# One transpose per probability tile: high and low halves side by side in a four-deep buffer

## The diff under test

The high and the low part of a tile's probabilities now stand side by side in one buffer, `p_both`, whose low half begins at column w, the tile's width; it is four deep. One transposing DMA of 2n blocks, issued once the low part is made, takes the place of two of n blocks. ScalarE waits, ahead of the high part of tile k, for the transpose of tile k - 4; GpSimd waits only for the high part.

```diff
--- before.py
+++ after.py
@@ -66,6 +66,7 @@
     assert NP == QT
     WQK, WVO = (PIECES.index((w, 0)) for w in ("wqk", "wvo"))
     PT = 4
+    PB = 4

     def z_down(t):

@@ -191,10 +192,8 @@
         v_hi = sb("v_hi", [P, 2, QT, P], F16)
         v_lo = sb("v_lo", [P, 2, QT, P], F16)
         prob = sb("prob", [P, 2, S], F32)
-        p_hi = sb("p_hi", [P, 2, S], F16)
-        p_lo = sb("p_lo", [P, 2, S], F16)
-        pt_hi = sb("pt_hi", [P, PT, QT, P], F16)
-        pt_lo = sb("pt_lo", [P, PT, QT, P], F16)
+        p_both = sb("p_both", [P, PB, 2 * S], F16)
+        pt_both = sb("pt_both", [P, PT, 2 * QT, P], F16)
         z_hi = sb("z_hi", [P, 2, P], F16)
         z_lo = sb("z_lo", [P, 2, P], F16)
         ident32 = sb("ident32", [P, P], F32)
@@ -296,8 +295,7 @@
         out_scale_ready = sem("out_scale_ready")
         p_hi_ready = sem("p_hi_ready")
         p_lo_ready = sem("p_lo_ready")
-        pt_hi_ready = [sem(f"pt_hi_ready{i}") for i in range(PT)]
-        pt_lo_ready = [sem(f"pt_lo_ready{i}") for i in range(PT)]
+        pt_ready = [sem(f"pt_ready{i}") for i in range(PT)]
         pv_done = sem("pv_done")
         z_hi_ready = sem("z_hi_ready")
         z_lo_ready = sem("z_lo_ready")
@@ -357,17 +355,15 @@
             def slot(it, k):
                 kh = k - LAG_HI
                 if exists(it, kh):
-                    pp, pt, n = par(kh), kh % PT, tile_of(kh) + 1
+                    pb, pt, n = kh % PB, kh % PT, tile_of(kh) + 1
                     made, used = (tiles(it, i) if isinstance(it, int) else sp.to_reg(tiles(it, i))
                                   for i in (kh, kh - PT))
-                    for src, dst, ready, read in ((p_hi, pt_hi, p_hi_ready, pt_hi_ready), (p_lo, pt_lo, p_lo_ready, pt_lo_ready)):
-
-
-                        sp.wait_ge(consts_ready, CONSTS)
-                        sp.wait_ge(ready, made)
-                        if exists(it, kh - PT):
-                            sp.wait_ge(pv_done, used)
-                        sp.dma_start_transpose(dst[:, pt, 0:n, :], src[:, pp, 0:n * P]).then_inc(read[pt], 16)
+                    sp.wait_ge(consts_ready, CONSTS)
+                    sp.wait_ge(p_lo_ready, made)
+                    if exists(it, kh - PT):
+                        sp.wait_ge(pv_done, used)
+                    sp.dma_start_transpose(pt_both[:, pt, 0:2 * n, :],
+                                           p_both[:, pb, 0:2 * n * P]).then_inc(pt_ready[pt], 16)
                 if k % QT == WVO + 2 and k < SLOTS and not (isinstance(it, int) and 2 * it + k // QT + 2 >= H):
                     sp.wait_ge(piece_full, pieces(it, k, WVO))
                     load_weights(it * 2 + (k // QT + 2))
@@ -407,10 +403,8 @@
             def slot(it, k):
                 if exists(it, k):
                     w, pp = (tile_of(k) + 1) * P, par(k)
-                    if exists(it, k - 2):
-                        pool.wait_ge(pt_lo_ready[(k - 2) % PT], transposed(it, k - 2))
                     pool.wait_ge(p_hi_ready, tiles(it, k))
-                    nc.gpsimd.tensor_tensor(out=p_lo[:, pp, 0:w], in0=prob[:, pp, 0:w], in1=p_hi[:, pp, 0:w],
+                    nc.gpsimd.tensor_tensor(out=p_both[:, k % PB, w:2 * w], in0=prob[:, pp, 0:w], in1=p_both[:, k % PB, 0:w],
                                             op=ALU.subtract).then_inc(p_lo_ready, 1)
                 if isinstance(it, int) and it == PAIRS - 1:
                     residual(k - (SLOTS - QT) - LN2_LAG - 1)
@@ -520,8 +514,7 @@
                     return
                 hp, pt, n = hpar(k), k % PT, tile_of(k) + 1
                 if part == 0:
-                    pe.wait_ge(pt_hi_ready[pt], transposed(it, k))
-                    pe.wait_ge(pt_lo_ready[pt], transposed(it, k))
+                    pe.wait_ge(pt_ready[pt], transposed(it, k))
                     if k % QT == 0:
                         pe.wait_ge(piece_hi_done, pieces_rounded(it, k - QT, NP - 1))
                         pe.wait_ge(piece_lo_done, pieces(it, k - QT, NP - 1))
@@ -529,9 +522,9 @@
                         pe.wait_ge(z_hi_ready, tiles(it, k - 1))
                         pe.wait_ge(z_lo_ready, tiles(it, k - 1))
                 for b in (range(0, n // 2), range(n // 2, n))[part]:
-                    mm(z_ps[:, 0:P], v_hi[:, hp, b, :], pt_hi[:, pt, b, :], start=(b == 0), stop=False)
-                    mm(z_ps[:, 0:P], v_hi[:, hp, b, :], pt_lo[:, pt, b, :], start=False, stop=False)
-                    last = mm(z_ps[:, 0:P], v_lo[:, hp, b, :], pt_hi[:, pt, b, :], start=False, stop=(b == n - 1))
+                    mm(z_ps[:, 0:P], v_hi[:, hp, b, :], pt_both[:, pt, b, :], start=(b == 0), stop=False)
+                    mm(z_ps[:, 0:P], v_hi[:, hp, b, :], pt_both[:, pt, n + b, :], start=False, stop=False)
+                    last = mm(z_ps[:, 0:P], v_lo[:, hp, b, :], pt_both[:, pt, b, :], start=False, stop=(b == n - 1))
                 if part == 1:
                     last.then_inc(pv_done, 1)

@@ -707,9 +700,9 @@
                 if exists(it, k):
                     w, pp = (tile_of(k) + 1) * P, par(k)
                     act.wait_ge(exp_done, tiles(it, k))
-                    if exists(it, k - 2):
-                        act.wait_ge(pt_hi_ready[(k - 2) % PT], transposed(it, k - 2))
-                    nc.scalar.copy(p_hi[:, pp, 0:w], prob[:, pp, 0:w]).then_inc(p_hi_ready, 1)
+                    if exists(it, k - PB):
+                        act.wait_ge(pt_ready[(k - PB) % PT], transposed(it, k - PB))
+                    nc.scalar.copy(p_both[:, k % PB, 0:w], prob[:, pp, 0:w]).then_inc(p_hi_ready, 1)

             def exponentials(it, k):
                 if exists(it, k):
```

## The computation

```python
def _L0_attn_ref(x, W_K, W_Q, W_V, W_O):
    k = jnp.einsum('ihd,bpd->biph', W_K, x)
    q = jnp.einsum('ihd,bpd->biph', W_Q, x)
    v = jnp.einsum('ihd,bpd->biph', W_V, x)
    scores = jnp.einsum('biph,biqh->biqp', k, q)
    mask = jnp.tril(jnp.ones((pos, pos), dtype=x.dtype))
    masked = scores * mask - jnp.float32(10000000000.0) * (1.0 - mask)
    attn = jax.nn.softmax(masked / jnp.sqrt(jnp.float32(d_head)), axis=-1)
    z = jnp.einsum('biqp,biph->biqh', attn, v)
    z_flat = jnp.transpose(z, (0, 2, 1, 3)).reshape(b, pos, -1)
    return jnp.einsum('df,bqf->bqd', W_O, z_flat)

def _L0_ffn_ref(x, factors, bias):
    mixed = jnp.einsum('btd,rde->bte', x, factors)
    return mixed / math.sqrt(rank) + bias

x = x + _L0_attn_ref(_layernorm(x, axis=-1), W_K, W_Q, W_V, W_O)
x = x + _L0_ffn_ref(_layernorm(x, axis=-1), factors, bias)
```

## Where the time went without the edit

| | before |
|---|---|
| median of 3, us | 1228.4 |
| profiled execution, us | 1223.6 |
| its span, us | 1221.8 |
| TensorE matmul busy | 1142.8 us (94%) |
| VectorE busy | 935.0 us (77%) |
| ScalarE busy | 751.6 us (62%) |
| GpSimd busy | 598.5 us (49%) |
| queue of SyncE, share of the 16 DMA engines | 74.8% |
| chain that ended last, TensorE's share | 85% |
| mean granted clock of TensorE | 0.982 |

### Profiler output for the unedited kernel

How to read it: one execution, slowest core, us unless ns; L and a number is a source line. 1 busy time by engine, 2 the same in 40 slices (tenths; PEclk the granted TensorE clock), 3 DMA queues, 4 the chain that set the end, 5 groups by cost and what they waited for, 6 DMA issues and landing times.

```text
span 1221.8 us, 33572 instructions
## 1 busy us (share of the span) xinstructions
PE 1142.8 (94%) x12104; PEld 846.5 (69%) x12104; DVE 935.0 (77%) x2584; ACT 751.6 (62%) x1068; POOL 598.5 (49%) x307
## 2 busy tenths in 40 slices
PE   5699998999989999899999999899998999999787
PEld 4367776686767767677776867577775777777565
DVE  6577877687867878678786877678786787877796
ACT  3366766576656666567665666566665666666653
POOL 1354555454544545445454454455544454555454
PEclk8899999999999999999999999999999999999999
DMA  5168778787788868787787877888688887877854
GB/s 171 28 106 149 140 137 140 124 133 136 144 119 138 139 130 137 118 140 139 140 137 125 133 129 146 118 141 140 127 146 111 148 141 135 139 130 128 134 111 107
DMA packets 591497, 159.82 MB, mean 131 GB/s; under 512 B 574816, under 2 KB 591328, under 8 KB 591328
## 3 DMA queue, kind: packets, MB, share of 16 engines
q1 hardware_dynamic: 591328, 157.49, 74.8%
HBM read 12.71 MB, written 2.10 MB: 12 GB/s over the span
## 4 chain that ended last, share of the span: by engine, by line
PE 85%; DVE 5%; issue 3%; ACT 3%; POOL 2%; DMA 1%; SPq 0%; ACTq 0%; DVEq 0%; POOLq 0%
PE m_ps L450 13%; PE z_ps L532 9%; PE s_ps L584 9%; PE s_ps L585 9%; PE s_ps L586 9%; PE z_ps L533 9%; PE z_ps L534 9%; PE m_ps L459 7%; PE o_ps L602 2%; PE o_ps L603 2%; PE o_ps L604 2%; ACT prob L721 2%; POOL p_lo L413 1%; PE s_ps L590 1%; PE m_ps L442 1%
## 5 line engine op out<-in xcount | busy, mean ns | idle before, releaser
L413 POOL TENSOR_TENSOR p_lo<-prob,p_hi 128x1280 f16<-128x1280 f32 (+15 forms) x256 | 573.3, 2254 | 577.5 <-ACT p_hi L712 351.0
L532 PE MATMUL z_ps<-pt_hi,v_hi 128*128 128x128 f16 x2176 | 393.9, 220 | 21.0 <-issue 12.6
L721 ACT ACTIVATE prob<-s_ps,exp_bias,c_score 128x1280 f32<-128x1280 f32 (+15 forms) x256 | 322.7, 1261 | 137.6 <-POOL p_lo L413 117.1
L533 PE MATMUL z_ps<-pt_lo,v_hi 128*128 128x128 f16 x2176 | 393.8, 220 | 0.0
L534 PE MATMUL z_ps<-pt_hi,v_lo 128*128 128x128 f16 x2176 | 393.6, 220 | 0.0
L712 ACT CAST p_hi<-prob 128x1280 f16<-128x1280 f32 (+15 forms) x256 | 279.9, 1093 | 19.9 <-DMA pt_hi<-p_hi 18.4
L584 PE MATMUL s_ps<-k_hi,q_hi 128*128 128x512 f16 (+3 forms) x640 | 222.5, 348 | 23.5 <-issue 19.8
L532 PEld LDWEIGHTS z_ps<-pt_hi,v_hi 128*128 128x128 f16 x2176 | 214.6, 99 | 42.1 <-issue 26.8
L533 PEld LDWEIGHTS z_ps<-pt_lo,v_hi 128*128 128x128 f16 x2176 | 214.3, 99 | 17.1 <-issue 2.1
L585 PE MATMUL s_ps<-k_lo,q_hi 128*128 128x512 f16 (+3 forms) x640 | 222.4, 347 | 0.0
L586 PE MATMUL s_ps<-k_hi,q_lo 128*128 128x512 f16 (+3 forms) x640 | 219.8, 347 | 0.0
(11 more groups left out here) (138 smaller groups left out, 1798.4 us busy)
## 6 DMA issues: line engine op xcount, KB each, us to landing
pt_hi<-p_hi SPq DMA_TRANSPOSE x256, 3.6
pt_lo<-p_lo SPq DMA_TRANSPOSE x256, 3.7
acc<-in_L_attn_x SPq DMA_DIRECT2D x4, 512.0 KB, 6.8
w_raw<-in_L_attn_W_Q SPq DMA_DIRECT2D x16, 128.0 KB, 2.1
w_raw<-in_L_attn_W_K SPq DMA_DIRECT2D x16, 128.0 KB, 2.2
w_raw<-in_L_attn_W_V SPq DMA_DIRECT2D x16, 128.0 KB, 2.3
w_raw<-in_L_attn_W_O SPq DMA_DIRECT2D x16, 128.0 KB, 2.5
f_raw<-in_L_ffn_factors SPq DMA_DIRECT2D x1, 2048.0 KB, 12.3
```

Source lines behind the costliest of these rows:

```text
L413: nc.gpsimd.tensor_tensor(out=p_lo[:, pp, 0:w], in0=prob[:, pp, 0:w], in1=p_hi[:, pp, 0:w], op=ALU.subtract).then_inc(p_lo_ready, 1)
L532: mm(z_ps[:, 0:P], v_hi[:, hp, b, :], pt_hi[:, pt, b, :], start=(b == 0), stop=False)
L533: mm(z_ps[:, 0:P], v_hi[:, hp, b, :], pt_lo[:, pt, b, :], start=False, stop=False)
L721: nc.scalar.activation(prob[:, pp, 0:w], s_ps[:, :, :].rearrange("p b n -> p (b n)")[:, b0 * BANK:b0 * BANK + w], ACT.Exp, bias=exp_bias[: ...
```

## A guess before measuring

TensorE was taken to bound the steady part. From 1228.4 us, 12.6 us of waits ahead of the values were subtracted and 1 us for the start and end added, giving 1217 us, range 1210 to 1231.

## Measured

New time over old: 1.0504, so slower.

The kernel with the change takes 1288.86 us (median of 4, 1286.32 to 1292.11) against 1227.62 us of the kernel before (median of 4, 1223.15 to 1230.45). The ratio is 1.0504, 95% interval 1.0464 to 1.0544: 61 us slower.

The account below looks back on a forecast made before the run.

Parts of the forecast that it names:

- the high part no longer travels while GpSimd makes the low part: Transposes of the high and low parts: losing the overlap was to cost about 1 us at the kernel's start and end.
- almost all of the removed waits lay off the path: GpSimd's 226.3 us of waiting for transposes and most of ScalarE's 117.1 us go, mostly without effect, as TensorE doesn't wait for them.
- all 12.6 us of TensorE's waits ahead of the product with the values were credited to tile 13: TensorE before the values: earlier landing of tile 13's transpose, at 601.5 against a need at 603.0, removes up to 12.6 us.
- its transposes stood behind the weight loads: SyncE's stream at tile 13: weight loads delay both transposes; after the change the joint one can be issued at about 595.
- the pause at the jump back of the loop: TensorE ahead of the scores: 19.8 us, one gap of about 3 us per loop iteration, untouched by the transposes.
- The rival: Double transpose lands 1 to 2 us later at tile 13 and other wide tiles: 16 us more, 1244 us; slower had 0.15.

## Review

### Why the prediction was wrong

**Forecast: faster, 1217 us; measured 1288.9 us, 61 us slower than before.** The main cause is that the high half no longer travels while GpSimd makes the low half, and both then land after TensorE wants them, at the two tiles that have no time to spare: tile 15 (16 blocks) and tile 11 (12 blocks) of each head. A kernel with the new four-deep buffer but two transposes, the high one issued as soon as the high half was made, took 1219.3 us; the same kernel with only that issue moved behind the low half took 1276.1 us. That one wait costs 56.8 us.

**The step that failed: "the high part no longer travels while GpSimd makes the low part, which costs about 1 us at the start and end of the kernel."** It was priced as if it could matter only where the pipeline fills and drains, and no wait for a wide tile other than tile 13 was reckoned with. But TensorE takes a tile four slots after its scores, and for tile 15 the deadline falls 10.6 us after GpSimd starts on the low half. Before, only half of the data was still under way then. After, the whole is: GpSimd 4.1 us, then a transpose of 32 blocks that lands 8.2 us later, 12.3 us in all. In the steady part tile 15 had no wait before, but for 1.0 us in the last head, and has 18.4 us in 14 waits now; tile 11's went from 9.7 us in 9 waits to 23.7 us in 11. That almost all of the removed waits lay off the path was right: GpSimd's 226.3 us vanished and bought no time, as TensorE had not waited for GpSimd.

**A second step that failed: all 12.6 us of TensorE's waits ahead of the product with the values were credited to tile 13.** The one wait that was looked at, 0.78 us, is tile 13, and what was said of it fits: its transposes stood behind the weight loads, and with the change its wait is gone. But tile 13 had 2.0 of the 12.6 us; 9.7 were tile 11. So the gain to be had there was 2.0 us and not 12.6. With the high half early and the buffers four deep the kernel is faster, 1219.3 us (ratio 0.9927), and that this is near the forecast of 1217 us is luck: tile 11 still had 8.3 us of waits, the waits ahead of the values fell by 3.3 us in all, from 12.6 to 9.3, and the spans of the two profiled executions differ by 3.4 us. Where the rest of the 9.6 us between the medians comes from isn't shown.

**A third: the pause at the jump back of the loop, which the transposes were said not to touch.** It was 19.8 us in six jumps before and is 27.6 us after. At all twelve jumps the fetch of instructions begins directly behind a run of transpose packets that keeps the DMA engines full, and TensorE goes on 2.5 to 2.7 us later. That run is 0.6 us long before and 1.6 us after, where the transpose has double width, and the fetch begins 0.3 to 1.1 us into TensorE's pause before and 1.6 to 2.3 us into it after. That is read from the times in the traces; no run moved this transpose alone.

**Two things that the forecast left out.** First, the clock. Behind a pause of 2.6 us the granted clock of TensorE fell to 0.50, 1.2 GHz in place of 2.4, for some 3 us before it was full again; over the run it was 0.968 against 0.982. TensorE was 18.4 us busier for the same matmuls, about 15 of them by the clock, an estimate from its 68.9 against 39.4 us of busy time at the lower level. A sum of pauses alone would have come to some 50 us of the 68.5 us between the spans. Second, a side effect of changed timing. In 6 of 15 heads GpSimd's subtraction for tile 9 now began before VectorE was through with two products of one element per partition, one of which then lasted 2.5 us in place of 0.15, with TensorE waiting for the scale behind it. With the high half early for tiles 15 and 11 alone, and joint transposes for the others, the kernel took 1245.2 us, and when GpSimd's subtraction was made to wait for those products as well, 1229.1 us, the time of the kernel before.

**The rival was right in kind and too small.** It had the double transpose landing 1 to 2 us late at tile 13 "and at one or two other wide tiles per head", 16 heads times 1 us, for 1244 us. Tile 13 was not late. Tiles 15 and 11 were, and TensorE's waits for transposes came to 43.6 us and not to 16: the count of 16 took one late tile per head, and neither the clock nor the products nor the jump were in it. It was given 0.15.

**What stays open.** With both halves late but in transposes of single width the kernel took 1276.1 us, 12.7 us less than with the joint transpose. The wait for transposes doesn't account for that, as it was longer there (51.4 against 45.7 us); the pause at the jump (18.7 against 27.6 us) and the wait for the scale (none against 9.0 us) do in the main. Why GpSimd and the two products meet in some heads and not in others wasn't followed. With the joint transpose and one slot more before the values no wait for a transpose was left, and the kernel still took 1257.0 us. It had 24.7 us of waiting for VectorE, one of the two products lasted 2.57 us in 14 heads, and TensorE was busy for 1159.9 us at a granted clock of 0.978, 17.6 us more than with the high half early at 0.979; that isn't explained in full.

### What to carry to other kernels

Before two transfers are joined, compare for the widest tile the time from the last input's readiness to landing with the time until its reader wants it; the first half's head start is part of that slack even when no engine shows a wait. An engine whose waits are removed buys nothing if the bounding engine didn't wait for it, and it will start its work at other moments: look what runs beside it there. Two changes in one edit (depth of a buffer, width of a transfer) are to be timed apart: here the depth gave 0.7% and the joint transfer cost 5.7% (1288.9 against 1219.3 us). And a total of waits is to be split by tile before it is credited to the one wait that was looked at: here 2.0 of 12.6 us belonged to it.

### What the runs showed of the hardware

**A small VectorE operation can be held for the whole of a GpSimd operation.** The two products `c_score` and `c_out` (one element per partition, both inputs tensors in SBUF) last 0.15 us alone and about 2.5 us when they start inside GpSimd's 2.61 us subtraction; they end with it. Neighbouring reductions and operations on PSUM ran beside GpSimd at their usual length. It isn't a matter of two tensor inputs alone: the scaling of a 128x4 piece of the identity by one number per partition (`top_diag`) took 0.23 us in the two heads where GpSimd stood still and 0.64 to 0.65 us in the fourteen where it ran, each time ending within 0.04 us of the end of a GpSimd operation, before the change as after it. Other operations of one element per partition with one tensor input, `exp_bias` among them, kept their 0.21 us beside GpSimd. The Trainium skill, in GPSIMD Engine Reference, section Specifications, says that GpSimd's SBUF interfaces are shared with VectorE and that VectorE instructions with two SBUF inputs contend. The traces agree with 0.15 against 2.5 us: the products have two such inputs, and `z_lo`, the same operation with one of its inputs in PSUM, kept its 0.29 us at 602.68 us after, inside a subtraction of GpSimd from 602.45 to 604.83.

**A pause can cost more than its length.** Behind one of 2.61 us the granted clock of TensorE was 0.50 from 670 to 672 us and 0.81 from there to 674; behind pauses of 1.59 and 1.85 us it stayed at 1.00. TensorE's busy time was 1142.8 us before and 1161.2 us after for the same 12104 matmuls, of which 39.4 and 68.9 us at the lower level.

**At the loop's jump the fetch of instructions comes behind a transpose.** In the six kernels with four slots from the scores to the values, six jumps each, it began directly behind a run of transpose packets, and in 35 of the 36 jumps TensorE went on 2.5 to 2.7 us after it began. Where that transpose had single width the run took 0.6 us and TensorE paused for 2.7 to 3.9 us; where it had double, 1.6 us and 4.1 to 5.0 us. With one slot more before the values the two don't line up so: at four of six jumps no transpose packets ran ahead of the fetch, and TensorE still paused for 2.9 to 3.4 us.

**A transpose of double width lands later, but in less than twice the time.** The median from issue to landing was 3.6 us for the high halves and 3.7 us for the low ones, and 5.2 us for both in one; the longest were 6.0 and 8.4 us.
